# The order of work in a 512-token slot: where the statistics, the token halves and the Wo scaling stand on five engines

**Trace summary.** How to read it: one execution, slowest core, us unless ns; L and a number is a source line. 1 busy time by engine, 2 the same in 40 slices (tenths; PEclk the granted TensorE clock), 3 DMA queues, 4 the chain that set the end, 5 groups by cost and what they waited for, 6 DMA issues and landing times.

```text
span 646.1 us, 9185 instructions
## 1 busy us (share of the span) xinstructions
PE 587.7 (91%) x3409; PEld 506.4 (78%) x3409; DVE 501.0 (78%) x823; ACT 413.8 (64%) x585; POOL 390.2 (60%) x310
## 2 busy tenths in 40 slices
PE   8967899899998989899998989899898999997995
PEld 7755787787887878787887878788787878896975
DVE  5684558887888888987789787887798876857296
ACT  4423866848676785866587685766668485658160
POOL 2693664756767474765857465666857566546263
PEclk8997999999999999999999999999999999999798
DMA  9512255463555455453655455455545436030101
GB/s 349 170 44 98 83 132 146 131 196 98 147 180 132 163 130 196 112 171 110 164 163 137 157 142 190 122 119 176 152 153 128 159 99 163 1 99 2 42 0 66
DMA packets 104653, 84.37 MB, mean 131 GB/s; under 512 B 66192, under 2 KB 91808, under 8 KB 104352
## 3 DMA queue, kind: packets, MB, share of 16 engines
q1 hardware_dynamic: 104320, 82.98, 43.5%
q10 hardware_dynamic: 288, 0.79, 0.3%
HBM read 46.94 MB, written 22.67 MB: 108 GB/s over the span
## 4 chain that ended last, share of the span: by engine, by line
PE 35%; DVE 21%; POOL 17%; DMA 10%; ACT 8%; issue 6%; SPq 3%; DVEq 0%; ACTq 0%; POOLq 0%
PE drive L1203 11%; PE fc_ps L1159 9%; PE pair L1159 8%; POOL sq_lo L482 7%; PE pair L1203 6%; DVE m_tok L913 4%; DMA rows_y<-stat_rows_y 3%; DMA stat_rows_y<-moments_y 3%; POOL moments_m L476 2%; DMA m_planes<-by_token 2%; DVE spikes L943 2%; ACT hidden_f L646 2%; DVE state L934 2%; DVE stats_y L857 2%; POOL moments_y L476 2%
## 5 line engine op out<-in xcount | busy, mean ns | idle before, releaser
L482 POOL TENSOR_TENSOR sq_lo<-hidden_f,sq_hi 128x512 fp32r<-128x512 f32 x126 | 171.6, 1367 | 133.9 <-ACT sq_hi L656 133.9
L1203 PE MATMUL drive<-proj_hi,sq_hi 128*128 128x256 f32 x480 | 140.2, 292 | 31.7 <-DVE spikes L943 18.4
L1203 PE MATMUL drive<-proj_lo,sq_hi 128*128 128x256 f32 x480 | 135.7, 283 | 0.0
L1203 PE MATMUL drive<-proj_hi,sq_lo 128*128 128x256 f32 x480 | 135.5, 282 | 0.0
L1203 PEld LDWEIGHTS drive<-proj_hi,sq_hi 128*128 128x128 f32 x480 | 91.2, 190 | 43.1 <-DVE spikes L943 24.1
L646 ACT ACTIVATE hidden_f<-fc_ps 128x512 f32<-128x512 f32 x128 | 75.0, 587 | 52.4 <-PE fc_ps L1159 52.3
L1159 PE MATMUL fc_ps<-m_hi,fc_hi 128*128 128x512 f32 x256 | 101.3, 396 | 0.8 <-ACT m_hi L693 0.5
L1159 PE MATMUL fc_ps<-m_hi,fc_lo 128*128 128x512 f32 x256 | 101.1, 395 | 0.0
L1203 PEld LDWEIGHTS drive<-proj_lo,sq_hi 128*128 128x128 f32 x480 | 91.3, 190 | 0.0
L1203 PEld LDWEIGHTS drive<-proj_hi,sq_lo 128*128 128x128 f32 x480 | 91.3, 190 | 0.0
L656 ACT ACTIVATE sq_hi<-hidden_f 128x512 fp32r<-128x512 f32 x128 | 80.7, 631 | 5.8 <-DVE hidden_f L990 2.3
(11 more groups left out here) (142 smaller groups left out, 1205.5 us busy)
## 6 DMA issues: line engine op xcount, KB each, us to landing
xt<-x_tok SPq DMA_DIRECT2D x16, 512.0 KB, 5.5
xr<-x_tok SPq DMA_DIRECT2D x16, 512.0 KB, 7.2
out_tok<-x SPq DMA_DIRECT2D x15, 512.0 KB, 3.4
h<-x_ch SPq DMA_DIRECT2D x14, 512.0 KB, 6.3
rows_x<-stat_rows_x SPq DMA_DIRECT2D x14, 512.0 KB, 4.5
m_planes<-by_token SPq DMA_DIRECT2D x14, 512.0 KB, 3.0
y_planes<-by_token SPq DMA_DIRECT2D x13, 512.0 KB, 2.8
rows_y<-stat_rows_y SPq DMA_DIRECT2D x13, 512.0 KB, 4.0
```

What stands on the lines that cost most here:

```text
L482: nc.gpsimd.tensor_tensor(sq_lo[:, k, :], sq[:, k % SQ, :], sq_hi[:, k, :].bitcast(F32), ALU.subtract).then_inc(sq_lo_ready, 1)
L1203: last = nc.tensor.matmul(out[:, c * D:(c + 1) * D], x[:, c * P:(c + 1) * P], w, start=start and i == 0, stop=stop and i == len(weights) - 1)
```

**Old kernel.**

- median of 3 runs: 648.69 us (647.89 to 649.72)
- the profiled execution: 647.9 us, span 646.1 us
- mean granted TensorE clock: 0.981
- TensorE matmuls busy: 587.7 us, 91%
- VectorE / ScalarE / GpSimd busy: 501.0 / 413.8 / 390.2 us (78 / 64 / 60%)

**Reference program.**

```
mod = (silu(c) @ wmod) in six rows per batch: sa, ca, ga, sb, cb, gb   (ga, gb held away from zero by 0.25)
h = layernorm(x) * (1 + ca) + sa
q, v = h @ Wq.T, h @ Wv.T ; state = decay scan of v over the tokens ; y = layernorm(q * state)*gamma + beta
x = x + ga * ((y * silu(h @ Wg.T)) @ Wo.T)
m = layernorm(x) * (1 + cb) + sb
drive = square(relu(m @ W_fc.T)) @ W_proj.T          (256 -> 1024 -> 256)
x = x + gb * (spikes counted over 5 steps of a leaky neuron driven by drive) / 5
```

**Patch.** The order of work changes on all engines, and no arithmetic does.

- TensorE: `attn_out` directly behind the queries (in slot 0 after chunks 2 to 4), then chunks 2 to 5 in a row, gates, chunks 6 and 7. `turn_back("m")` stands behind the first half of `project`; `turn_back("y")` also waits for the gate. The wait for the low part of `W_proj` is at the first `project`.
- ScalarE: `y_to_planes` ahead of chunk 2, `m_to_halves` behind chunk 3 in place of 5, `gating` behind chunk 7.
- GpSimd: `inverse_std("m")` behind the low part of chunk 2 in place of 3, `upper_m` right behind it, then the low parts of 3, 4 and 5. The scaling and the low part of Wo go to VectorE. Ahead of the slots, the low part of `W_proj` and the second gain go behind `inverse_std("x", 3)`; ScalarE waits for an earlier signal, `scale_b_ready`.
- SyncE: `reload_wo` between `m_to_memory` and `m_to_channels`.
- VectorE: `wo_times_gain` and `wo_low` around `m_low`; ahead of the slots the scan of tile 2 and `normalise_m` come earlier; in the last FFN slot GpSimd takes the low part of chunk 6.

```diff
 # SyncE
                     m_to_memory(s + B)
-                    m_to_channels(s + B)
                 if s % 2 == 0 and live(s, A):
                     reload_wo(s // 2 + 1)
+                if live(s, B) and not goes_back("m", s):
+                    m_to_channels(s + B)
 # GpSimd, slot
-                if live(s, 0):
+                if starts(s):
                     for k in range(2, 4):
                         low(s, k)
                 if live(s, B):
                     inverse_std("m", s + B)
-                if live(s, 0):
-                    low(s, 4)
+                if live(s, 0) and not starts(s):
+                    low(s, 2)
                 if live(s, B) and not goes_back("m", s):
                     upper_m(s)
-                if live(s, 0) and not ends(s):
-                    low(s, 5)
+                if live(s, 0):
+                    for k in range(4 if starts(s) else 3, 6):
+                        low(s, k)
...
                 if ends(s):
-                    low(s, 5)
+                    low(s, 6)
...
-                if s % 2 == 0 and live(s, A):
-                    wo_times_gain(s // 2 + 1)
                 if live(s, S):
                     inverse_std("x", s + S)
-                if s % 2 == 0 and live(s, A):
-                    wo_low(s // 2 + 1)
 # GpSimd, ahead of the slots
-            then(nc.gpsimd.tensor_scalar(rows_b, rows_b, 1.0, None, ALU.add))
+            nc.gpsimd.tensor_scalar(rows_b, rows_b, 1.0, None, ALU.add).then_inc(scale_b_ready, 1)
             wo_low(0)
-            then(hold_from_zero(1))
-            gain_b = gain_rows[:, 1, :]
-            nc.gpsimd.tensor_scalar(gain_b, gain_b, 1.0 / STEPS, None, ALU.mult).then_inc(mod_ready, 1)
-            weight_low(3, raw_proj, proj_hi[:, :, :], proj_lo[:, :, :])
...
             inverse_std("x", 3)
+            weight_low(3, raw_proj, proj_hi[:, :, :], proj_lo[:, :, :])
+            then(hold_from_zero(1))
+            gain_b = gain_rows[:, 1, :]
+            nc.gpsimd.tensor_scalar(gain_b, gain_b, 1.0 / STEPS, None, ALU.mult).then_inc(mod_ready, 1)
 # ScalarE, slot
-                if live(s, 0):
+                if starts(s):
                     hidden(s, 2)
+                    hidden(s, 3)
                 if live(s, A) and not goes_back("y", s):
                     y_to_planes(s)
-                if live(s, 0):
-                    for k in range(3, 6):
-                        hidden(s, k)
+                if live(s, 0) and not starts(s):
+                    hidden(s, 2)
+                    hidden(s, 3)
+                if starts(s):
+                    hidden(s, 4)
                 if live(s, B) and not goes_back("m", s):
                     m_to_halves(s)
+                if live(s, 0):
+                    for k in range(5 if starts(s) else 4, F):
+                        hidden(s, k)
                 if live(s, A):
                     gating(s)
-                if live(s, 0):
-                    for k in range(6, F):
-                        hidden(s, k)
 # VectorE, slot (the two functions moved from GpSimd)
+                if s % 2 == 0 and live(s, A):
+                    wo_times_gain(s // 2 + 1)
                 if live(s, B):
                     m_low(s, p)
+                if s % 2 == 0 and live(s, A):
+                    wo_low(s // 2 + 1)
 # VectorE, ahead of the slots
+            scan(0, 0, [0])
             stats_of("y", -1, 1)
+            normalise_m(-1, 3)
             stats_settled("y", -1)
             moments_of("y")
-            scan(0, 0, [0])
-            normalise_m(-1, 3)
 # TensorE, slot
-                if live(s, 0):
-                    hidden(s, q, 2)
+                if starts(s):
+                    for k in range(2, 5):
+                        hidden(s, q, k)
                 if live(s, B):
...
                     attn_out(s, p)
                 if live(s, 0):
-                    for k in range(3, 6):
+                    for k in range(5 if starts(s) else 2, 6):
                         hidden(s, q, k)
...
-                if live(s, B) and goes_back("m", s):
-                    turn_back("m", s + B)
                 if live(s, A) and goes_back("y", s):
                     pe.wait_ge(x1_ready, s + B + 1)
                     y_to_tokens(s)
                 if live(s, 0):
                     project(s, 0)
+                if live(s, B) and goes_back("m", s):
+                    turn_back("m", s + B)
                 if live(s, A) and goes_back("y", s):
+                    pe.wait_ge(gate_ready, s + A + 1)
                     turn_back("y", s + A)
```

More of the change, by code:

```diff
@@ L194, in adaln_block @@
             sem, ("m_tok_ready", "m_halves_ready", "m_halves_out", "m_in"))
+        scale_b_ready = sem("scale_b_ready")
         gains_out, ga_in, gb_in = map(sem, ("gains_out", "ga_in", "gb_in"))
@@ L804, in _ @@
             h_high(-1)
-            act.wait_ge(mod_ready, 3)
+            act.wait_ge(scale_b_ready, 1)
             modulate_m(-1, 1)
@@ L951, in attn_residual @@
                 wait(dve, attn_summed, H * t + H)
+                if t == 2:
+                    dve.wait_ge(ffn_lo_ready, 2)
                 nc.vector.tensor_tensor(x1[:, r, :, :].rearrange("p c d -> p (c d)"), o_sums(s)[:, :],
@@ L982, in h_low, with wo_times_gain, wo_low @@
                                         ALU.subtract).then_inc(h_lo_ready, 1)
+            def wo_times_gain(b):
+                dve.wait_ge(wo_in, 16 * b + 16)
+                dve.wait_ge(ga_in, 16 * b + 16)
+                nc.vector.tensor_tensor(raw_wo, raw_wo, over_blocks(ga_row, H), ALU.mult).then_inc(wo_scaled, 1)
+            def wo_low(b):
+                dve.wait_ge(wo_hi_ready, b + 1)
+                nc.vector.tensor_tensor(wo_lo[:, :, :], raw_wo, wo_hi[:, :, :].bitcast(F32), ALU.subtract)\
+                    .then_inc(wo_lo_ready, 1)
             def last_hidden(s):
@@ L991, in last_hidden @@
                                             ALU.mult).then_inc(sq_ready, 1)
-                for k in range(6, F):
+                for k in range(7, F):
                     dve.wait_ge(sq_hi_ready, s * F + k + 1)
@@ L1211, in project @@
             def project(s, first):
+                if s == 0:
+                    pe.wait_ge(ffn_lo_ready, 2)
                 if first == 0:
@@ L1223, in project_last @@
             def project_last(s, k, blocks):
-                if k >= 6:
-                    pe.wait_ge(last_lo_ready, k - 5)
+                if k == F - 1:
+                    pe.wait_ge(last_lo_ready, 1)
                 else:
@@ L1371, in _ @@
             turn_back("y", 1)
-            pe.wait_ge(ffn_lo_ready, 2)
             slots(pe, slot)
```

**Predicted.** TensorE, busy 91%, bounds the kernel, its waits hanging on `m_tok`'s start. Twelve middle slots -9.2, start 0, slots 13 to 15 +3.2, -0.5, -1.2: -7.7, from 647.9 to 640.2 profiled, 641 as median; range 633 to 650 us.

**Effect.** Faster: a run takes 1.7% less time than it did.

The changed kernel took 637.97 us (median of 4 runs, 637.02 to 639.76), the kernel before 649.12 beside it: ratio 0.9834, interval 0.9807 to 0.9861, 11 us less where 7.7 were forecast and inside the range. The other 3 us lie between executions: the profiled one is the fastest of its four before and the slowest of its four after. Over the four after, the time falls as the granted clock rises (639.76 at 0.981, 637.02 at 0.987).

The account below looks back on a forecast made before the run.

Parts of the forecast that it names:

- M earlier: Each slot's start of `m_tok` comes 1.39 us earlier, 17.42 behind TensorE's slot start; no gain where VectorE is late.
- `m_tok` at 1.65: VectorE's `m_tok` shortens from 2.71 to 1.65 us, a gain of 1.06, because nothing on GpSimd can run beside it.
- stays at 2.71, 654 us: Rival, chance 0.06: `m_tok` keeps its length because 1.65 had another cause; 1.06 more per slot, 654 us in all.
- The stall at `m_to_halves`: ScalarE's chunks 4 to 7 queue behind `m_to_halves`; TensorE idles about 1.2 us ahead of chunk 6, `project` starts later.
- The last low part: GpSimd's last low part in a slot ends 12.25 us behind `m_tok`'s start; next slot starts 6.50 later.
- VectorE's tail: VectorE's next first spike pass comes 20.2 us behind `m_tok`'s start, 20.9 on even slots with the Wo operations.
- the rival: Chance 0.12: GpSimd collisions delay VectorE's next spike pass to a mean 21.3 us or more behind `m_tok`'s start; 651.6 us.
- D+15.63: Where VectorE is late, `m_tok` starts 15.63 us behind VectorE's first spike pass, taken as unchanged by the change.
- Wo's move: Two Wo operations moved to VectorE in even slots, some 0.7 us of them not covered by `m_low`'s shortening.
- Period: Middle slots take 36.17 us, set by TensorE, into even ones and 36.5, set by VectorE, into odd ones.
- Start: Slot 0's `m_tok` comes 2 to 4 us later, but nothing is taken for the start; bounds -2 and +3.
- End: Last slots: slot 13 longer by 3.2 us, slot 14 shorter by 0.5, slot 15 shorter by 1.2.

Follow-up runs that it names:

- the wrong order: Changed kernel with chunk 2's low part ahead of `inverse_std("m")` on GpSimd, as the prediction had assumed: 644.54 us, ratio 0.992.
- the prologue's kernel: Changed kernel with `W_proj`'s low part and the gain row ahead of `inverse_std("x", 3)` on GpSimd before the slots: 632.39 us, ratio 0.9745.

**Why the prediction was right, and where it was wrong.**

The change was faster with M earlier in every slot, as forecast, and the forecast stall did arise. That the total came within 0.4 us in the profiled pair is in part luck: the twelve slots gained 1.7 less than forecast, the ends together 2.2 more, and a misreading stood in each slot with two errors of opposite sign.

- **M earlier.** T+17.42 was summed for the wrong order; that order, built, gives 17.41. The actual one has nothing of chunk 2 ahead of `inverse_std("m")`, and M is T+16.02.
- **`m_tok` at 1.65** failed: 2.70. The rival "stays at 2.71, 654 us" had the length right and the cause wrong (1.65 did have the cause named), and its price left out that M gains 1.39 more. The end of `m_tok`, T+18.72, is 0.35 from the 19.07 forecast: two errors of one misreading that nearly cancel by luck.
- **The stall at `m_to_halves`** came as described, with TensorE idle ahead of chunk 6 (0.8 from the time at which it could start; about 1.2 forecast). Chunk 6 is at M+4.41, `project` at M+7.72, 1.0 and 1.1 later than forecast, which is the longer `m_tok`.
- **The last low part** is the term that was mis-sized: M+12.25 taken, 13.88 measured, 12.85 in the order assumed. `inverse_std("y")` was put at 1.3 and has two instructions, 2.0 together. The lower bound was mis-added too: its terms, 6.5, 1.3, 1.3 and twice 1.38, make 11.8 and not 11.6. The 6.50 behind it is 6.55.
- **VectorE's tail.** D' is M+20.8 and M+22.0 in turn (20.2 and 20.9 forecast), a mean of 21.4, beyond the 21.3 from which the rival was to decide. The forecast's own terms, `m_low` at M+16.1 to 16.6, 2.04 and twice 1.28, make 20.7 to 21.2, not 20.2. The parts came out otherwise: `m_high` at M+15.98 (15.0 to 15.5), `m_low` 1.21 and only at M+17.85, behind `h_lo` at 2.76 and Wo's scaling. The rival did not decide, because the other half of its sum, D+15.63, no longer holds: with `attn_out` close behind the queries M follows D by 14.48 where VectorE has no gap (466.44 to 480.92). It was close: VectorE's 36.48 is level with TensorE's 36.45. That Wo's move costs VectorE some 0.7 was wrong in sign: left on GpSimd it costs 6 us in all.
- **Period.** 36.17 and 36.5 in turn were forecast; it is 36.45 throughout, 12 slots 437.4 for 435.7.
- **Start.** Nothing was forecast, -0.4 measured. M of slot 0 is 2.5 later, 81.51 (2 to 4 forecast), the first low part at 73.37 (73 to 75).
- **End.** Slot 13 +3.9 (+3.2), slot 14 -1.2 (-0.5), slot 15 -3.0 (-1.2, at most -2). The 0.2 for TensorE's pace in slot 13 is shown by no run: the granted clock is 1.00 there before and after. In slot 15 the forecast left the clock out. Before, TensorE idled 2.23 for VectorE's low parts and its granted clock was 0.66 from 631 to 636 us; after, it idles 0.61 and the clock stays at 1.00:

```profile
631.38 0.46 PE L1203 MATMUL pair<-proj_hi,sq_hi 128*128 128x256 f32 x1 [2.23 <-DVE sq_lo L994]
```

```profile
624.61 0.38 PE L1221 MATMUL pair<-proj_hi,sq_hi 128*128 128x256 f32 x1 [0.61 <-POOL sq_lo L484]
```

Sum: -7.5 - 0.4 + 3.9 - 1.2 - 3.0 = -8.2, with rounding the 8.1 of the spans.

**What to carry to other kernels.**

Write the slot as a chain of stretches that each end at a named instruction, and price an order by the stretch it shortens and by the one it lengthens: here every order moved only M-T or the row of GpSimd's low parts behind M. Two edits that each remove a stall from one stretch do not add when the same engine's row stands behind both. Read the order of instructions from the new code, not from the list of moved lines.

**What the runs showed of the hardware.**

A VectorE operation that reads two inputs from SBUF (the memory of the tiles; the matmul results `pair`, `fc_ps` and `drive` lie in another, PSUM) and a GpSimd operation on SBUF that would overlap do not run at once; one waits for the other. `h_lo` (2.76) ends at 461.77, 1.09 behind the end of GpSimd's add at 460.68, and alone takes 1.19 to 1.23; with Wo on GpSimd `m_lo` ends 1.08 behind the end of GpSimd's scaling, at 465.47. It goes the other way too: the add of only 64 columns took 1.30 beside `h_lo`:

```profile
304.83 1.30 POOL L503 TENSOR_TENSOR x<-x,spikes 128x64 f32<-128x64 f32 x1
```

Where one of the two inputs lies in PSUM, as `drive` does in the last step of the spike count, both run at their own length side by side:

```profile
448.31 1.23 DVE L945 TENSOR_TENSOR spikes<-drive,gb_row 128x1024 f32<-128x1024 f32 x1
```

```profile
448.29 1.29 POOL L484 TENSOR_TENSOR sq_lo<-hidden_f,sq_hi 128x512 fp32r<-128x512 f32 x1
```

The Trainium skill's page "SBUF — State Buffer", section "SBUF: two separate sides", says that a VectorE operation with two SBUF inputs and a GpSimd operation that reads SBUF share a pair of ports as an exclusive lock: whichever starts first has it for its whole instruction, and the other blocks. The traces agree with it in `m_tok` too (2.70 with GpSimd's 1.30 beginning 0.07 ahead, 1.67 without).

What was not expected is where such a collision costs nothing: with most of the add left out, Wo's scaling went from 2.89 to 0.81 and the slot stayed as long.

TensorE's granted clock has two levels here, 1.00 (2.4 GHz) and 0.50 (1.2 GHz); the values between are means of a stretch. It was lower behind some stands: 0.57 behind 10.78 us without work in slot 0 of the changed kernel, 0.66 behind 2.23 us in slot 15 of the kernel before (0.50 from 632.3 to 634.3). The length of the stand alone does not tell: behind 2.75 us in slot 0 of the prologue's kernel it stayed at 1.00, and around the same stand of 3.70 us in slot 14 a stretch of 12 us had 0.88 in the changed kernel and 0.75 in the prologue's.
